# A table of block numbers laid out in rows of 20 words, one row for each turn of the attention loops

### Which function is being tuned?

```python
def _gatv2(x, src, dst, eattr, Wl, Wr, We, att, b, n):
    xl = x @ Wl
    xr = x @ Wr
    ee = eattr @ We
    xj = xl[src]
    h = jax.nn.leaky_relu(xj + xr[dst] + ee, SLOPE)
    logits = h @ att
    m = jax.ops.segment_max(logits, dst, n)
    ex = jnp.exp(logits - m[dst])
    denom = jax.ops.segment_sum(ex, dst, n)
    alpha = ex / denom[dst]
    out = jax.ops.segment_sum(xj * alpha[:, None], dst, n)
    return out + b
...
h = jnp.maximum(_layernorm(x, axis=-1), 0.0)
x = x + _L0_gnn_ref(h, edge_weight, src, dst)
h = jnp.maximum(_layernorm(x, axis=-1), 0.0)
x = x + _L1_gnn_ref(h, edge_index, edge_attr_2, ...)
h = jnp.maximum(_layernorm(x, axis=-1), 0.0)
x = x + _L2_gnn_ref(h, edge_index, edge_weight, ...)
h = jnp.maximum(_layernorm(x, axis=-1), 0.0)
x = x + _L3_gnn_ref(h, edge_index, L3_gnn_W, L3_gnn_b)
```

### What does the change do?

`tab` grows from 220 words to 23 rows of 20 words. Row i holds the last 8 block numbers of turn i-1 in words 0 to 7 and the 10 of turn i in words 8 to 17. A load of n words for turn i begins at word 20 i + 8 - back, where back is 0 for VectorE, 4 or 8 for TensorE, and n for the last load behind the turns; each of these is a multiple of 4 words, 16 bytes. How many words each load takes, and how many loads there are, is as before. The table is now filled by two transfers, one for the turns' own words and one for the words of the turn before. In `build_matrices`, the register values that SyncE and TensorE wait for are masked with 8191 first, which leaves their values as they are.

```diff
--- before.py
+++ after.py
@@ -36,6 +36,7 @@
 TW = 264
 HEADS = 4
 DH = D // HEADS
+TAB_BACK, TAB_ROW = 8, 20
 DUMP = NP
 BIG = 2.0 ** 100
 FAR = 80.0
@@ -59,6 +60,7 @@
 SPLIT = 112
 STEPS = -(-(NWIN + NSUB - 1) // SU) * SU
 STAGED = -(-STEPS // P) * P
+STEP_BITS = 8191
 HELD = SU
 AW = 2 * P + 8
 EXTRA = 2 * P
@@ -132,8 +134,9 @@
 def blocks_on(nc, m, engine):
 
     def load(first, n, turn):
+        back = n - U if n > U else n if isinstance(turn, int) and turn == TURNS else 0
         _, values = nc.values_load_multi_w_load_instructions(
-            m.tab[0:1, bass.ds(first, n)], engines=[engine], min_val=0, max_val=NB,
+            m.tab[0:1, bass.ds(turn * TAB_ROW + TAB_BACK - back, n)], engines=[engine], min_val=0, max_val=NB,
             skip_runtime_bounds_check_because="the list of groups has blocks 0 to NB only")
         return values
     return load
@@ -417,8 +420,11 @@
             for r in (0, 1):
                 sp.dma_start(t["stores"][r], t["stores_dram"][r:r + 1, :]).then_inc(read, 16)
             sp.wait_ge(laid, 16 * 2)
-            sp.dma_start(m.tab[0:1, 0:NG], m.block_of[0:NG].rearrange("(a g) -> a g", a=1)).then_inc(read, 16)
-            sp.wait_ge(read, 16 * 4)
+            by_turn = m.block_of[0:NG].rearrange("(a i u) -> a i u", a=1, u=U)
+            tab = m.tab[:, :].rearrange("a (i u) -> a i u", u=TAB_ROW)
+            sp.dma_start(tab[:, 0:TURNS, TAB_BACK:TAB_BACK + U], by_turn).then_inc(read, 16)
+            sp.dma_start(tab[:, 1:TURNS + 1, 0:TAB_BACK], by_turn[:, :, U - TAB_BACK:U]).then_inc(read, 16)
+            sp.wait_ge(read, 16 * 5)
             sp.wait_ge(stacked, 16 * 2 * len(WE_PARTS))
 
         @block.gpsimd
@@ -607,7 +613,7 @@
                 steps, place = of
                 q = u % 4
                 sp.wait_ge(stored[q], 32 * nth(u, turn, 4, KU))
-                sp.wait_ge(done, steps)
+                sp.wait_ge(done, steps & STEP_BITS)
                 for lo, hi in ((0, SPLIT), (SPLIT, SROWS)):
                     sp.dma_start(t["pairs"][k * SROWS + lo:k * SROWS + hi, :], kept[lo:hi, bass.ds(place, 1), :].rearrange(
                         "p s c -> p (s c)")).then_inc(stored[q], 16)
@@ -676,7 +682,7 @@
             def multiply(t4, u, turn, of):
                 if of is not None:
                     for q in range(4):
-                        pe.wait_ge(stored[q], of[q])
+                        pe.wait_ge(stored[q], of[q] & STEP_BITS)
                 pe.wait_ge(carried, t4 + 1)
                 pe.wait_ge(weighed, t4 + 1)
                 for j in range(4):
@@ -1923,7 +1929,7 @@
         m.We_bc = {f"L1_gnn_We{c}": sb(f"We{c}_rows", P, 2, D) for c in (1, 2)}
         m.mean, m.gain = sb("mean", P, D), sb("gain", P, D)
         m.att_relu, m.junk = m.mean, m.gain
-        m.tab = sb("tab", 1, NG, dt=I32)
+        m.tab = sb("tab", 1, (TURNS + 1) * TAB_ROW, dt=I32)
 
         m.src_col, m.eaT, m.lin = ring("src_col", RG, P, T, dt=I32), ring("eaT", R, P, WIN, dt=BF16), ring("lin", R, P, T)
         m.xr = m.xr3[:, :, :].rearrange("p b c -> p (b c)").bitcast(F32).rearrange("p (b c) -> p b c", b=NB + 1)
```

### What did one profiled run look like?

How to read it: one execution, slowest core, us unless ns; L and a number is a source line. 1 busy time by engine, 2 the same in 40 slices (tenths; PEclk the granted TensorE clock), 3 DMA queues, 4 the chain that set the end, 5 groups by cost and what they waited for, 6 DMA issues and landing times. The chain is left out here.

```text
span 6476.5 us, 112764 instructions
## 1 busy us (share of the span) xinstructions
PE 4962.1 (77%) x28202; PEld 3616.4 (56%) x28559; DVE 4612.1 (71%) x17132; ACT 3308.1 (51%) x8567; POOL 3157.0 (49%) x3441
## 2 busy tenths in 40 slices
PE   4999999957777877784777777778377666667799
PEld 2444446835555655562656555556255555555588
DVE  8999993446777777775777677777477777777721
ACT  5888882025555555542555555555255555555520
POOL 2444446625555555532555555563255555555400
PEclk9999999979999999997999999999699999999999
DMA  2233347834444444422444444442233333333264
GB/s 57 62 90 103 114 119 262 308 96 99 105 103 106 105 106 106 107 64 64 104 102 105 104 102 105 105 107 66 65 98 100 101 101 102 101 100 101 74 161 115
DMA packets 606518, 695.46 MB, mean 107 GB/s; under 512 B 243043, under 2 KB 512656, under 8 KB 599802
## 3 DMA queue, kind: packets, MB, share of 16 engines
q0 software_dynamic: 128832, 362.75, 22.4%
q1 hardware_dynamic: 477370, 329.75, 18.5%
HBM read 589.91 MB, written 102.19 MB: 107 GB/s over the span
## 5 line engine op out<-in xcount | busy, mean ns | idle before, releaser
L982 POOL DMA_INDIRECT gath<-table,src_col x880 | 845.4, 961 | 892.0 <-issue 623.6
L982 POOL DMA_INDIRECT h<-table,src_col x880 | 840.7, 955 | 584.4 <-issue 584.4
L1121 PE MATMUL psum<-xr 128*128 x3520 | 1040.5, 398 | 36.1 <-ACT xr L1083 18.8
L1070 ACT CAST rows<-psum 128x128 bf16<-128x128 f32 x440 | 116.7, 265 | 1200.9 <-remote 762.6
L705 DVE SCALAR_TENSOR_TENSOR xr<-xr,gath,psum 128x259 f32<-128x259 f32 x1440 | 685.8, 476 | 27.1 <-PE psum L689 5.7
L1206 POOL DMA_INDIRECT gath<-table,src_col x440 | 423.3, 962 | 498.6 <-issue 335.1
L1121 PEld LDWEIGHTS psum<-xr 128*128 128x128 f32 x3520 | 550.5, 197 | 203.0 <-issue 54.3
L1007 DVE TENSOR_REDUCE seen<-psum 128x1 f32<-128x512 f32 x440 | 303.6, 690 | 496.2 <-PE psum L1132 357.4
L1001 DVE SCALAR_TENSOR_TENSOR zs<-zs,mean 128x256 f32<-128x256 f32 x1760 | 649.6, 423 | 0.0
L1206 POOL DMA_INDIRECT h<-table,src_col x440 | 421.9, 959 | 298.8 <-issue 298.8
L1122 PE MATMUL psum<-We,eaT 128*128 128x256 bf16 x1760 | 489.4, 278 | 0.0
(11 more groups left out here) (330 smaller groups left out, 11867.1 us busy)
## 6 DMA issues: line engine op xcount, KB each, us to landing
locrow<-g_locb SPq DMA_DIRECT2D x660, 128.0 KB
pairs<-xr SPq DMA_DIRECT2D x640, 115.5 KB
xr<-pairs SPq DMA_DIRECT2D x13, 1716.0 KB
gath<-table,src_col POOLq DMA_INDIRECT x1320
h<-table,src_col POOLq DMA_INDIRECT x1320
xr<-pairs SPq DMA_DIRECT2D x25, 832.0 KB
acc<-pairs SPq DMA_DIRECT2D x12, 1716.0 KB
xr<-pairs SPq DMA_DIRECT2D x13, 1584.0 KB
```

The lines of the kernel that those rows point to most:

```text
L982: pool.indirect_dma_start(m.gath[r][:, j, :], None, table, bass.IndirectOffsetOnAxis(m.src_col[r][:, j:j + 1], 0)).then_inc(gathered[r], 16)
L1121: nc.tensor.matmul(zb[q][:, j, :], m.hot[r][:, j, :], blk(m.xr, b, 0, D), start=True, stop=False)
```

### How fast was the old version?

| | us |
|---|---|
| time, median of 3 (5437.91 to 5441.76) | 5441.03 |
| span of the profiled execution | 6476.5 |
| busy in the span: PE / DVE / ACT / POOL | 4962.1 / 4612.1 / 3308.1 / 3157.0 |
| first GATv2 loop in the span | about 1403 to 2880 |
| GAT loop in the span | about 4640 to 6150 |

### What was expected?

VectorE and TensorE, handing groups back and forth, were taken to sit close to the attention loops' path: 1.3 us for each of 33 turns, 43 us, counted as 40 after slack; masks and second transfer 0 to 2. Predicted 5401 us (5370 to 5431).

### Faster or slower?

The edit hardly moved the run time (+0.26%).

| | us |
|---|---|
| time before, median of 9 (5430.14 to 5441.76) | 5437.91 |
| time after, median of 9 (5446.91 to 5455.01) | 5450.55 |
| ratio, 95% interval | 1.0026 (1.0017 to 1.0035) |
| span of the profiled execution after | 5453.0 |

The change made the kernel 0.26% slower. It did what it says: every long load is gone. These are all the loads from the table in the kernel after, by line and engine (count, ns min/median/max); they answer to the earlier trace rows.

What follows compares the result with a forecast made beforehand.

Steps and rivals of the forecast that it cites:

- All table loads get short: Attention loops: with every load on 16 bytes, all take the short length; surplus 41 us on VectorE, 74 us on TensorE.
- A long load exposes about 1.3 us of its turn, 43 us in all: Attention loops: the two engines' stalls lie side by side, about 1.3 us for each of 33 turns, 43 us.
- The two engines' stalls don't add: Start of a long turn: TensorE's exposed 1.41 us and VectorE's idle 2.27 us lie side by side, about 1.3 us counted.
- What a load exposes comes off the time (40 us): Attention loops: of the 43 us exposed, 40 us come off, the rest turning into VectorE's longer waits for TensorE.
- The masks cost 0 to 2 us: Masks on waited values, with the second small table transfer: 0 to 2 us, in stages where VectorE has its own work.
- The other side as the prediction named it: Loops held by gathers or code supply, and matrix-stage register operations cost 10 us: 5451 us; slower given 0.03.
- the stall only covered it: Part of the other side: in the loops, the load stall only covered another limit, such as gathers or code supply.

Runs made afterwards that it cites:

- every load long: Changed kernel with each table row's words two words further on, so every VectorE and TensorE table load begins 8 bytes inside 16: 5507.2 us.

### Why was the prediction wrong?

Predicted were 5401 us (5370 to 5431), 40 us faster; measured were 5450.55 against 5437.91, 12.6 us slower. The main cause of the outcome is in two parts. The masks on TensorE's waited values cost about 9 us in the stage that builds the matrices, ahead of the loops: with the masks alone and the old table the kernel took 5446.8 us against 5438.0. And what the short loads gained in the GAT loop, 25 us, the two GATv2 loops lost again, 13 us each, because GpSimd's gathers took over as their limit: with one gather of four left out, the kernels with the old table and with the rows differ by 63 us (5453.9 and 5390.8), where with all gathers they took 5446.8 and 5450.6.

The pace of the gathers could be read before the change, from the start of one turn of the first GATv2 loop in its trace:

```profile
2026.83 0.95 POOL L982 DMA_INDIRECT gath<-table,src_col  x1 [0.30 <-issue]
...
2028.08 0.95 POOL L982 DMA_INDIRECT gath<-table,src_col  x1 [0.30 <-issue]
...
2029.33 0.95 POOL L982 DMA_INDIRECT gath<-table,src_col  x1 [0.30 <-issue]
```

- **All table loads get short: right.** VectorE's went from 2.30 to 1.07 us in the odd turns, TensorE's from 3.35 to 1.34 and from 4.29 to 1.60.
- **A long load exposes about 1.3 us of its turn, 43 us in all: right in kind, too small.** In the loops with the old table a turn after a long load takes 51.6 us against 49.9 (GATv2), and the GAT loop grows by 2.2 us for each of its long loads. 22 x 1.7 and 11 x 2.2 make 62 us, and 63 came out where one gather of four was left out and the gathers were no limit. The two engines' stalls don't add, as the prediction had it, but the exchange makes the longer one count nearly whole: TensorE's surplus is 2.0 and 2.7 us.
- **What a load exposes comes off the time (40 us): wrong, and this is the step that failed.** The prediction compared the two engines that have the loads, counted only their slack towards each other, and did not put the third engine's floor beside the turn time. GpSimd's gathers come every 1.25 us, in the lines above too, which is 50.0 us for a turn of 40. GpSimd's busy share of 49% hid this, since the 0.3 us between two gathers isn't counted as busy, and since the profiled span was 1035 us too long. The three loops of that profile were 1469.5, 1476.1 and 1485.4 us; less 1035 they leave 3396 us for 66 turns, an estimate of 51.5 us a turn. By that mean, a shorter exchange between VectorE and TensorE had 1.5 us a turn to give before it met the gathers. In the GATv2 loops, as the old table's turns of 49.9 and 51.6 us show, it had 0.75, and a turn of 49.9 lies below the floor; in the GAT loop, at 52.8 us a turn, it had 2.8.
- **The floor rose when it was met, which the prediction didn't have.** The floor of 50.0 us alone would still have left a gain of 0.75 us a turn, 33 us in the two GATv2 loops. The turn came out at 51.4. Once VectorE waits for gathers it runs in step with them, and one gather in nearly every group begins just behind the start of one of VectorE's products by the attention vector and takes 1.10 us in place of 0.95; with the old table 6% of all gathers do, in the changed kernel 21%. The kernel with long loads in the GATv2 loops and short ones in the GAT loop shows it from the other side: it is the fastest kernel here that does all the gathers, 5425.3 us.
- **The masks cost 0 to 2 us: wrong.** I reasoned that VectorE has its own work there. It has, 195 of 200 us, but TensorE can't run ahead of it by more than four PSUM banks, so a longer pause of TensorE at a turn's start reaches VectorE. The pause grew by 0.21 us, 9.2 us for 44 turns, and the stage, from VectorE's first sum to its last, by 8.7 us (934.4 to 943.1): 5.8 us of it is idle time of VectorE, and 3.0 us is longer instructions, whose cause isn't known. With the masks on TensorE applied twice the kernel took 5478.3 us, 28 us more.
- **The other side as the prediction named it came close:** gathers hold the loops and the masks cost 10 us, 5451 us, against 5450.55. It was given a chance of 0.03, and that the number came out is in part luck. Its picture holds for the masks and the GATv2 loops of the changed kernel; "the stall only covered it" doesn't, as the kernel with the old table wasn't held by gathers, and the GAT loop was a plain gain.

The Trainium skill, in "SBUF — State Buffer", section "Who interferes with whom", says that a VectorE instruction with two SBUF inputs contends with a GpSimd instruction that reads SBUF. The traces agree: VectorE's products by the attention vector have two SBUF inputs, and in the GATv2 loops of seven traces all 1544 gathers that began 0.05 to 0.22 us behind a product's start were stretched to 1.0 us or more, while of 8196 that began clear of it none took longer than 0.96 us.

What stays open: no run moved these products or took one of their operands out of SBUF, so that they stretch the gathers is read from the times in the traces and not from an edit; whether the new table by itself costs the few us by which 5450.6 exceeds 5446.8, which the intervals (1.0017 to 1.0035 and 1.0007 to 1.0025) don't separate, though in the traces the stretches between the loops, which the loops' lengths leave out, are 2.7 and 4.0 us longer in the changed kernel (142.5 against 139.8 us and 140.8 against 136.8); and SyncE's masks, which weren't tried alone.

### What carries over to other kernels?

A stall that is taken off two engines is worth at most the distance to the next engine's own floor: work that out as the pitch of its operations (start to start) times their number in a turn, from the timeline, not from its busy share, and against a turn time scaled to the timed runs. Where that distance is below a few per cent, look whether the engines will then run in step, since a collision that was met now and then can then be met in every round. To find such a collision, set the start of each slow instruction against the start of the other engine's instructions, and not against their overlap. Change one loop at a time, and count register operations between a register load and the wait that uses it as time of that engine.

### What did the runs show of the hardware?

The length of a register load follows from its words and its alignment. From addresses on 16 bytes, 4, 8, 10, 14 and 18 words took 0.34, 0.60, 1.07, 1.34 and 1.59 us; from 8 bytes inside 16 the same counts took 1.00, 1.94, 2.30 (2.41 on TensorE), 3.34 and 4.28. The 10 words are VectorE's; the others are TensorE's, which loads 10 in each loop's first turn. These are the loads of the GAT loop on TensorE, changed kernel and every load long (the minimum is the last load, of 8 words):

```profile
L138 PEldq TENSOR_LOAD <-tab x23: 606/1593/1614, 3951.5 to 5088.6; - x23
```

```profile
L138 PEldq TENSOR_LOAD <-tab x23: 1939/4272/4297, 3955.1 to 5139.6; - x23
```

On 16 bytes each four words more added 0.25 to 0.27 us (4 to 8, 10 to 14 and 14 to 18 words), and the two words left over beyond eight added 0.47. From 8 bytes inside 16 the times come to 0.23 to 0.25 us a word. So a load on 16 bytes seems to take its words four at a time and the rest one by one, and one from 8 bytes inside 16 all of them one by one. By that, 12 words would load in some 0.86 us, sooner than 10; this is an estimate from these figures and wasn't tried.

The Trainium skill, "DMA: Bandwidth & Descriptors", section "Latency and other measured facts", gives a floor of about 600 ns for a `tensor_load`; here a load of four words took 343 ns, and the measurement decides.
